# Experts of a mixture: the third tile's transpositions put behind the first down product, result copies reordered, and a 64-row operand padded to 128 rows with zeros

### Which function is being tuned?

```python
def expert_step(y, params):
    wgu, wd, cw = params                 # (384, 512), (512, 192), (tokens,)
    gu = x @ wgu.T
    g, u = jnp.split(gu, 2, axis=-1)
    h = jax.nn.silu(g) * u
    y = y + h @ wd.T * cw[:, None]
    return (y, None)
```

### Which lines change?

In PE's turn the transpositions are split: tiles 0 and 1 as before, then the first tile of `down(e-1)`, then the third tile's transpositions, then the other two tiles of `down`. DVE copies the first result tile ahead of `keep`, the other two behind it. The fifth down product takes all 128 partitions: `dn_l` has zeros in partitions 0 to 63 of its last 512 columns (set once, at the start), so `down_low` is written as two instructions, one for 128 rows × 512 columns and one for 64 rows × 512. PE waits for the zeros once (`lows_clear`).

```diff
-                def transposes(e):
+                def transposes(e, tiles):
                     n, q, half = e
                     need(pe, gathered[q], 16 * SB * (half + 1))
-                    for j in range(SB):
+                    for j in tiles:
...
-                def down(e):
+                def down(e, tiles):
                     n, q, _ = e
                     need(pe, dn_split, n + 1)
                     need(pe, h_split, n + 1)
                     need(pe, h_stacked, n + 1)
-                    for j in range(SB):
+                    for j in tiles:
                         need(pe, y_copied, SB * n + j - 1)
...
-                            (h_h[:, q, 1, s], dn_h[:, q, wB]), (h_h[LO, q, 1, s], dn_l[LO, q, wB])], True, True).then_inc(y_done, 1)
+                            (h_h[:, q, 1, s], dn_h[:, q, wB]), (h_h[:, q, 1, s], dn_l[:, q, wB])], True, True).then_inc(y_done, 1)
 
                 def turn(e):
                     gate_up(e)
                     if is_expert(ahead(e, 1)):
-                        transposes(ahead(e, 1))
+                        transposes(ahead(e, 1), range(SB - 1))
                     if is_expert(ahead(e, -1)):
-                        down(ahead(e, -1))
+                        down(ahead(e, -1), range(1))
+                    if is_expert(ahead(e, 1)):
+                        transposes(ahead(e, 1), range(SB - 1, SB))
+                    if is_expert(ahead(e, -1)):
+                        down(ahead(e, -1), range(1, SB))
 
                 pe.wait_ge(id_set, 1)
-                transposes((0, 0, 0))
+                pe.wait_ge(lows_clear, 1)
+                transposes((0, 0, 0), range(SB))
...
                 def down_low(e):
                     n, q, _ = e
                     need(dve, dn_high, n + 1)
-                    dve.scalar_tensor_tensor(dn_l[:, q, :], raw[:, q, GU:GU + WD], WS, dn_h[:, q, :], ALU.mult, ALU.subtract).then_inc(dn_split, 1)
+                    dve.scalar_tensor_tensor(dn_l[:, q, 0:D], raw[:, q, GU:GU + D], WS, dn_h[:, q, 0:D], ALU.mult, ALU.subtract)
+                    dve.scalar_tensor_tensor(dn_l[LO, q, D:WD], raw[LO, q, GU + D:GU + WD], WS, dn_h[LO, q, D:WD], ALU.mult, ALU.subtract).then_inc(dn_split, 1)
...
+                    if is_expert(ahead(e, -1)):
+                        copy_out(ahead(e, -1), range(1))
                     if is_expert(ahead(e, 1)):
                         keep(ahead(e, 1))
                     if is_expert(ahead(e, -1)):
-                        copy_out(ahead(e, -1))
+                        copy_out(ahead(e, -1), range(1, SB))
...
+                dve.memset(dn_l[0:DB, :, D:WD], 0.0).then_inc(lows_clear, 1)
                 dve.wait_ge(id_in, 16)
```

More of the change, by code:

```diff
@@ L1969, in experts_on_slots @@
         idx_in, dest_in, loaded, gathered, y_sent = ([sem(f"{n}{q}") for q in range(2)] for n in ("idx_in", "dest_in", "loaded", "gathered", "y_sent"))
-        rows_clear = sem("rows_clear")
+        rows_clear, lows_clear = sem("rows_clear"), sem("lows_clear")
         block = ctx.enter_context(nc.Block())
@@ L2123, in turn @@
                     if is_expert(ahead(e, 1)):
-                        transposes(ahead(e, 1))
+                        transposes(ahead(e, 1), range(SB - 1))
                     if is_expert(ahead(e, -1)):
-                        down(ahead(e, -1))
+                        down(ahead(e, -1), range(1))
[3 more added lines that the diff above has]
+                        down(ahead(e, -1), range(1, SB))
                 pe.wait_ge(id_set, 1)
-                transposes((0, 0, 0))
+                pe.wait_ge(lows_clear, 1)
+                transposes((0, 0, 0), range(SB))
                 over_experts(pe, turn)
-                down((E - 1, 1, E // 2 - 1))
+                down((E - 1, 1, E // 2 - 1), range(SB))
         @block.scalar
@@ L2186, in keep, with copy_out @@
                     dve.tensor_copy(xT[:, q, :, 2 * P:3 * P], ps_t[:, (SB * q + 2) % 2, :, :]).then_inc(kept_dve, 1)
-                def copy_out(e):
+                def copy_out(e, tiles):
                     n, q, half = e
                     need(dve, y_sent[q], 16 * SB * half)
-                    for j in range(SB):
+                    for j in tiles:
                         need(dve, y_done, SB * n + j + 1)
@@ L2220, in _ @@
                 over_experts(dve, turn)
-                copy_out((E - 1, 1, E // 2 - 1))
+                copy_out((E - 1, 1, E // 2 - 1), range(SB))
 def combine_tokens(nc, flags, w8, y_tok, x_all, out):
```

### Where does the old version spend its time?

The page is one execution under the profiler, slowest core; times in us unless marked ns, Lnnn a source line. Parts: engine busy times, 40 slices in busy tenths (PEclk is TensorE's granted clock), DMA queues, the critical chain, the costliest instruction groups (busy, mean ns, idle before and its releaser), DMA issues. The chain is left out here.

```text
span 2545.3 us, 35327 instructions
## 1 busy us (share of the span) xinstructions
PE 2061.7 (81%) x11634; PEld 760.7 (30%) x11666; DVE 1519.8 (60%) x2332; ACT 1251.1 (49%) x1831; POOL 1309.5 (51%) x852
## 2 busy tenths in 40 slices
PE   4999999999999668998858888998844029999970
PEld 1222222222222133444312222222223015555430
DVE  5555555555555276765567777777625715665647
ACT  3666665677775254544226666666632024444420
POOL 2666666666666535766032232222122857777750
PEclk8999999999999878999959999999965559999985
DMA  2122221222210280000032223233110036666638
GB/s 96 39 72 64 76 64 39 64 76 62 75 56 27 65 244 1 1 1 1 3 69 55 49 53 60 57 60 59 33 44 34 1 96 198 195 193 204 199 109 331
DMA packets 176985, 204.99 MB, mean 81 GB/s; under 512 B 52503, under 2 KB 124695, under 8 KB 174657
## 3 DMA queue, kind: packets, MB, share of 16 engines
q1 hardware_dynamic: 153712, 163.97, 23.6%
q0 software_dynamic: 17408, 33.67, 4.1%
q10 hardware_dynamic: 5712, 5.45, 0.6%
HBM read 159.55 MB, written 59.93 MB: 86 GB/s over the span
## 5 line engine op out<-in xcount | busy, mean ns | idle before, releaser
L657 DVE TENSOR_REDUCE a_negmax<-a_ps_max 128x2 f32<-128x1024 f32 x256 | 312.2, 1220 | 226.9 <-PE a_ps_max L467 226.9
L1085 DVE TENSOR_REDUCE a_negmax<-a_ps_max 128x1 f32<-128x512 f32 x512 | 333.2, 684 | 119.8 <-PE a_ps_max L933 116.1
L1032 ACT ACTIVATE a_probs<-a_ps_st 128x512 f32<-128x512 f32 x512 | 288.9, 596 | 197.8 <-PE a_ps_st L954 195.5
L591 ACT ACTIVATE a_probs<-a_ps_st 128x1024 f32<-128x1024 f32 x256 | 262.0, 1024 | 209.0 <-PE a_ps_st L487 209.0
L427 POOL TENSOR_TENSOR a_added_up<-a_added_up,a_probs 128x1024 f32<-128x1024 f32 x128 | 301.1, 2353 | 29.7 <-ACT a_probs L591 27.4
L498 PE MATMUL a_ps_o<-a_probs,a_values 128*64 128x512 f32 x1024 | 276.2, 618 | 0.0
L427 POOL TENSOR_TENSOR a_added_up<-a_probs 128x1024 f32<-128x1024 f32 x64 | 150.3, 2349 | 227.7 <-ACT a_probs L591 227.7
L933 PE MATMUL a_ps_max<-a_k_st,a_q_st 96*128 96x512 f16 x512 | 201.6, 395 | 10.3 <-DVE a_negmax L1085 7.0
L954 PE MATMUL a_ps_st<-a_q_st,a_k_st 97*128 97x512 f16 x512 | 196.6, 386 | 7.6 <-ACT a_probs L1032 2.5
L43 PE MATMUL s_gu<-s_xT,s_gu_h 128*128 128x384 f16 x768 | 189.2, 329 | 1.9 <-DVE s_xT L2186 1.9
L650 DVE SCALAR_TENSOR_TENSOR a_qk_l<-a_ps_misc,a_qk_h 128x512 f16<-128x512 f32 x122 | 84.4, 691 | 137.0 <-ACT a_qk_h L574 137.0
(11 more groups left out here) (412 smaller groups left out, 4278.0 us busy)
## 6 DMA issues: line engine op xcount, KB each, us to landing
s_raw<-in_guT SPq DMA_DIRECT2D x32, 768.0 KB
a_inverse<-a_dram_inverse SPq DMA_DIRECT2D x128, 128.0 KB, 2.9
m_y_tok<-f_nothing SPq DMA_DIRECT2D x16, 1024.0 KB, 10.2
c_yg<-m_y_tok SPq DMA_DIRECT2D x16, 1024.0 KB, 8.8
a_ctx_in<-in_ctx SPq DMA_DIRECT2D x32, 256.0 KB, 3.0
a_w_raw<-in_wgT SPq DMA_DIRECT2D x32, 256.0 KB, 3.0
a_w_raw<-in_wuT SPq DMA_DIRECT2D x32, 256.0 KB, 3.1
a_w_raw<-in_wdT SPq DMA_DIRECT2D x32, 256.0 KB, 2.8
```

Of the source, the lines that this page charges most:

```text
L591: act.activation(probs[:, s % RING, :, :], ps_st[:, :, :], ACT.Exp).then_inc(exped, 1)
L657: dve.tensor_reduce(negmax[:, v % 2, :, i % KD], ps_max[:, :, :], AX.X, ALU.max, negate=True).then_inc(maxed, 1)
L1032: act.activation(probs[:, s // HG % 3, s % HG, :], ps_st[:, s % 2, :], ACT.Exp, scale=DH1 ** -0.5).then_inc(exped, 1)
L1085: dve.tensor_reduce(negmax[:, g % 2, at:at + 1], ps_max[:, i % 2, :], AX.X, ALU.max, negate=True).then_inc(maxed, 1)
```

### What were the times without the change?

| | |
|---|---|
| median of three runs | 2537.97 us (2537.76 to 2539.7) |
| profiled execution | 2547.25 us, span 2545.3 us |
| PE busy in the span | 2061.7 us (81%) |
| DVE, POOL, ACT busy | 1519.8, 1309.5, 1251.1 us |
| experts, first transposition to last gate/up product | from 2080.9 to 2459 us |

### Did it help?

Run time went down by 1.7%.

| | before | after |
|---|---|---|
| median, beside each other (6 runs each) | 2538.53 us (2537.76 to 2544.26) | 2496.84 us (2488.85 to 2503.55) |
| ratio | | 0.983, 95% interval 0.981 to 0.985 |
| profiled execution, span | 2547.25, 2545.3 us | 2490.1, 2488.3 us |
| first transposition of the experts | 2080.89 us | 2072.67 us |
| a turn of the loop | 11.90 us | 10.43 us |

The forecast was 2494 in a range of 2490 to 2507. The profiled executions lie 57 us apart, more than the medians: the experts start 8.2 us earlier in the one of after, and no code of the stages ahead was changed. So the stage is best read by itself. From the transpositions of turn 1 to the end of the last result copy it took 377.9 us before (2092.89 to 2470.80) and 331.2 after (2084.63 to 2415.81): 46.7 us less, where the sum said 44.5.

A forecast was written before the change was run, and what follows sets the result against it. TensorE sets the pace by its own order; removing the third-tile stall (24.6 us) and the fifth product's gaps (19.9) saves 44.5, taking the median from 2537.97 to 2493.5, said as 2494; own range 2490 to 2499, with GpSimd's case 2490 to 2507.

The forecast's parts named there:

- the sum: Expert stage: 24.6 us from the third tile's transpositions plus 19.9 from the zero rows, 44.5 us less in all.
- Zero rows: Fifth down product on TensorE: with 128 rows its gaps go, 0.207 us per tile, 19.9 us in all.
- whole drain: Fifth down product: a full array drain at each tiling-mode change would make the gain 0.33 per tile, 31.5 us; not adopted.
- Third tile: TensorE's third-tile transpositions, moved behind the first down product: the 0.82 us stall goes whole, 30 turns, 24.6 us.
- The cover of 0.26 us: Third tile's transpositions: they start at 1.98 of the turn, where before they started at 1.72, so ScalarE's awaited copy is over.
- The slack of 0.66 for the first result copy: VectorE: the copy ends at 2.86 of the turn; TensorE wants the emptied bank for the third product at 3.52.
- Weights: Expert weight loads: ordered by SyncE at about 8.2, landing within 7 us, 8.0 available before ScalarE's use; slack 1.
- the prediction's own signs of being wrong: Listed signs: 10.9 us turns with TensorE waiting, a 0.31 step left, idle time in new places, ScalarE waiting for s_raw.
- the stall moves: Rival, 8%: transpositions or third product still wait, or late weights delay gate/up through ScalarE; 2506 if half lost, 2518 if all.
- The forecast step: GpSimd: DMA issues stand until VectorE's SBUF-to-SBUF instructions end; bare turn 9.71 us, locking to TensorE's 10.46.
- The first rival: GpSimd sets the turn: stretches stay at 1.17, turn 10.88 us, 11.8 us lost again, 2499 to 2506; 18%.
- Slower by the port: Rival, 3%: VectorE's SBUF-to-SBUF instructions hold GpSimd for their whole length, turn 13.4 us, 42 us more, 2580.

### Why was the prediction right, point by point?

**Zero rows.** 19.9 us forecast; 20 by the medians of the part alone (2538.36 less 2518.42), 0.63 per turn. The full gain was the right bound: each border of a 64-row product costs 0.10. The Trainium skill (TensorEngine Tiling (Array Packing), Key Properties) says that changing the tiling mode drains the array. The trace shows no whole drain, by which the prediction's sum would have been 31.5.

**Third tile.** 24.6 forecast; 0.845 per turn where 0.82 stood, since the new border to the down product costs 0.89 and not 0.90 of a turn and the eight 0.45. By the medians of the part alone it was 27.6, of which about 2 are not accounted for by the turns. The cover of 0.26 us held.

**VectorE.** The slack of 0.66 for the first result copy was real: with keep in front of it the copy ends about 1.05 later and 0.47 is lost per turn.

**The stage's end.** The sum is 2.2 short. About 1 us lies in the loop (1.473 for 1.44, 29 times), the other in the last turns: in the profiled execution of before the last products ran partly at a granted clock of 0.50 (the 1.2 GHz level), which fell in 3 us (2463 to 2466) in which TensorE was busy for 1.44, and took up to 0.63 each; in the other twelve profiled executions none took more than 0.39. So this part of the gain belongs to one execution and not to the change.

**Weights.** Wrong in size, in two terms. I put the order at 8.2 and the landing within 7, which left a slack of 1. In the execution of after SyncE ordered them at 7.7 to 9.5, since it waits for the end of the gathers, and they landed 7.3 to 9.6 after the order (in the 14 turns for which the trace tells); so they are late in 14 of 29 turns, by up to 2.0. The 7 came from the stretch in which the hardware queue ran empty in the old turn. Whether the same bytes meet more of the sends and gathers in a shorter turn was not tested. ScalarE waiting for s_raw was one of the prediction's own signs of being wrong; by itself it cost TensorE nothing. The rival that held this (the stall moves, 8%) saw it reach TensorE through ScalarE. It reaches TensorE through GpSimd.

**GpSimd.** The forecast step was that it locks to a turn of 10.46, its issues being held to the end of VectorE's instructions. That is what the executions in step show, with stretches of 0.19 and 0.46 in the place of 0.71 and 0.46. The phase was another, though: the layout with the cast at 2.2 and the first gather stretched fits the loop's first turns (cast at 2.38, sends at 4.37, 5.74 and 7.25, the gather at 8.65 for 1.55), and then GpSimd settles 1.5 to 2 us later. And I treated the lock as firm, and it has an edge, about 4.58 by the working above: from a cast at 4.39 the execution of after came back; from 4.60 and 4.63 the next turns carried it on to 8.8, where the turn is 11.4. The first rival (GpSimd sets the turn, 10.88, 2499 to 2506) is therefore no alternative to the forecast but the second half of many executions: of 17 timed runs of the changed kernel 6 lie between 2488 and 2494 and 11 between 2496 and 2508. Only four of the 17 were profiled, two of each kind; for the others it is inferred from the time. Their clock does not part them: the mean granted clock is 0.915 to 0.918 in the six and 0.915 to 0.917 in nine of the eleven. The median lies between the two cases, and inside the range for that reason: an execution in step takes 2490 and not 2494, and that the mix came out 3 us from the forecast is luck.

**Slower by the port.** Its mechanism exists, and works both ways: VectorE's instructions grow too, L2186 from 0.69 to 1.29, which the rows of before did not show. The Trainium skill (SBUF — State Buffer, SBUF: two separate sides) states a lock for the whole instruction, taken by whichever of the two engines starts first, the other fully blocked. The trace agrees on who waits, while the loser grows by a little less than the other still runs: 0.57 of 0.71 and 0.37 of 0.50 us in the two pairs above. With 0.56 us more on GpSimd it costs 18 us, still far from the 42 that were won.

### What carries over to other kernels?

When the busiest engine is made faster, its neighbour's lack of slack can show as spread before it shows as time: two profiles of one kernel with a different length of turn in the same stage are worth more than ten medians. An engine that is held in step by another's instructions can have less slack than its idle time says; look for what can push it out of step (here weights about 1 us late, where 2 us late did nothing) and whether it finds back. And an operand with half the rows can be dearer than one padded with zeros: read the steps from start to start, since the lengths of the two, 0.38 and 0.39, don't tell.

### What did the runs show of the hardware beyond the expected?

- A 64-row product between 128-row ones delays itself and its successor by 0.10 us each; the same was seen ahead of a 128-row transposition.
- A DMA issue of GpSimd that starts inside an SBUF-to-SBUF instruction of VectorE ends 0.84 to 0.95 us after that instruction's end, whatever is left of it: 1.71, 1.46, 2.14 and 2.35 us instead of 1.0. Six of some 900 in the thirteen executions, begun within 0.04 us of it, were not held.
- Of VectorE's SBUF-to-SBUF instructions and GpSimd's subtraction, when they meet, the one that starts first keeps its length. Started second, L2186 grows from 0.69 to 1.29 us, the remainder from 0.55 to as much as 1.12, and the subtraction from 0.91 to 1.28.
